# Sparse attention in an adaLN block: the selection mask moves from TensorE products to minima on VectorE

### Which function is being tuned?

```python
# per head, n = 2048 tokens, blocks of 64, nb = 32, SEL = 8, WIN = 64
k_cmp = k.reshape(b, nb, BS, H, HD).mean(axis=2)
s_cmp = einsum('bnhd,bmhd->bhnm', q, k_cmp) * scale
p_cmp = softmax(where(cmp_mask, s_cmp, -1e30))
o_cmp = einsum('bhnm,bmhd->bnhd', p_cmp, v_cmp)
imp = p_cmp + 2.0 * cur_blk
sel = top_k(imp, SEL)[1]
blk_sel = one_hot(sel, nb).sum(-2) > 0
slc_mask = blk_sel[..., idx // BS] & causal
s_full = einsum('bnhd,bmhd->bhnm', q, k) * scale
o_slc = einsum('bhnm,bmhd->bnhd', softmax(where(slc_mask, s_full, -1e30)), v)
swa_mask = causal & (idx[:, None] - idx[None, :] <= WIN)
o_swa = einsum('bhnm,bmhd->bnhd', softmax(where(swa_mask, s_full, -1e30)), v)
o = o_cmp * g_cmp + o_slc * g_slc + o_swa * g_swa
```

### Which lines change?

The "W" slots go; 18 slots a head are left. The scores come out of TensorE unmasked. After the exponential, VectorE takes the minimum of `P` and a mask that is 0 for what is hidden and 2^127 for what is kept. Where a slot holds a diagonal block, VectorE first copies the band of the sliding window out of `P` (a minimum into `PW`) and then cuts the diagonal block with `tri`. The selection mask has one row per key block of 64 in `T_sb`; SyncE copies each row to 64 partitions of `M_sb` (8 buffers), a pair of transfers for each piece of a slot. `P_sb` has 8 buffers in place of 4. `SC` moves to slot 14 and both `T` to slot 17, other small tiles and the buffers of some weights move too.

```diff
@@ SyncE
+        def load_mask(h, p):
+            g, segs = SLOTS[p]
+            gs = h * NSL + p
+            if gs >= NM:
+                e.wait_ge(pm_rdy, gs - NM + 1)
+            for (c, q0, wd, c0) in segs:
+                for k in range(2):
+                    row = 32 + 2 * c + k
+                    src = T_sb[row:row + 1, h % 2, g * 512 + q0:g * 512 + q0 + wd]
+                    e.dma_start(out=M_sb[64 * k:64 * k + 64, gs % NM, c0:c0 + wd],
+                                in_=src.unsqueeze(1).broadcast_to([1, 64, wd])
+                                ).then_inc(m_ld[gs % NM], 16)
+        def masks_ahead(h):
+            e.wait_ge(f_evA, ACT_NO[("T", h, 0)])
+            for p in range(5):
+                load_mask(h, p)
+            e.wait_ge(f_evA, ACT_NO[("T", h, 1)])
+            for p in range(5, NM):
+                load_mask(h, p)
...
+            for p in range(NM, NSL):
+                load_mask(h, p)
+                for i in swaps.get(p - NM + 3, ()):
+                    swap(3 * (h + 1) + i)
@@ TensorE, scores
-            if kind == "D":
-                for (c, q0, wd, c0) in segs:
-                    qs = slice(g * 512 + q0, g * 512 + q0 + wd)
-                    diag = c < 8 and c >= 4 * g
-                    end = c0 + wd == 512
-                    mm = e.matmul(sb[:, c0:c0 + wd], eexp[:, c * 128:(c + 1) * 128],
-                                  T_sb[:, h % 2, qs], start=False, stop=end and not diag)
-                    if diag:
-                        mm = e.matmul(sb[:, c0:c0 + 128], ident, tri, start=False, stop=end)
@@ VectorE
+        def band(h, p):
+            k, gs = p % 5, h * NSL + p
+            P = P_sb[gs % NP]
+            e.wait_ge(p_rdy, gs + 1)
...
+            if k == 0:
+                e.tensor_tensor(PW[:, 0, 0, :], heads(P, p), own, ALU.min).then_inc(pw_rdy, 1)
+                e.tensor_tensor(heads(P, p), heads(P, p), tri, ALU.min).then_inc(tri_k, 1)
...
+        def select(h, p):
+            gs = h * NSL + p
+            b = gs % NM
+            P = P_sb[gs % NP]
+            m_val[b] += 32 * len(SLOTS[p][1])
+            e.wait_ge(m_ld[b], m_val[b])
...
+            e.tensor_tensor(P, P, M_sb[:, b, :], ALU.min).then_inc(pm_rdy, 1)
...
             for p in range(NSL):
                 gs = h * NSL + p
-                if p in WSEQ:
-                    e.wait_ge(p_rdy, gs + 1)
-                    which = 0 if p == 0 else 1
-                    e.tensor_tensor(P_sb[:, gs % 4, :], P_sb[:, gs % 4, :], swam[:, which, :],
-                                    ALU.mult).then_inc(pw_rdy, 1)
+                if p in BAND:
+                    band(h, p)
+                for q in MASK_AT.get(p, ()):
+                    select(h, q)
@@ the order
+PV_AT = {3: [("W", 0), ("W", 1)], 4: [("W", 2), ("W", 3)], 5: [("W", 4), ("D", 0), ("D", 1)],
+         6: [("D", 2), ("D", 3)], 7: [("D", 4)],
...
+MASK_AT = {}
+for _p in range(NSL):
+    MASK_AT.setdefault((2, 3, 4, 4, 5, 6, 7, 8)[_p] if _p < 8 else _p, []).append(_p)
+NP, NM = 8, 8
```

More of the change, by code:

```diff
@@ L21 @@
 CUR = 4194304.0
-KEYOFF = -32768.0
+KEEP = 2.0 ** 127
 EPS = 1e-5
@@ L70, in _consts_for_parity @@
     gen = np.concatenate([B1, B2, B1, B2], 1)
-    c["swam"] = np.concatenate([first, gen], 1).astype(BF)
-    c["tri"] = (KEYOFF * (tk > tq).astype(np.float32)).astype(BF)
+    c["swam"] = (KEEP * np.concatenate([first, gen], 1)).astype(BF)
+    c["tri"] = (KEEP * (tk <= tq).astype(np.float32)).astype(BF)
     return c
@@ L119, in _slots @@
     for g in range(2):
[L120 to L126, removed]
         c0 = 4 * g
         for o in (0, 8):
-            out.append(("D", g, [(o + c0, 0, 512, 0)]))
+            out.append((g, [(o + c0, 0, 512, 0)]))
         for o in (0, 8):
-            out.append(("D", g, [(o + c0 + 1, 128, 384, 0), (o + c0 + 3, 384, 128, 384)]))
-        out.append(("D", g, [(c0 + 2, 256, 256, 0), (8 + c0 + 2, 256, 256, 256)]))
+            out.append((g, [(o + c0 + 1, 128, 384, 0), (o + c0 + 3, 384, 128, 384)]))
+        out.append((g, [(c0 + 2, 256, 256, 0), (8 + c0 + 2, 256, 256, 256)]))
         if g == 1:
@@ L141 @@
 NSL = len(SLOTS)
[L142 to L150, removed]
+LAST_OF_G = {max(i for i, s in enumerate(SLOTS) if s[0] == g): g for g in range(2)}
+BAND = {5 * g + k: [(jl, a, 8 * a + jl) for jl, a in b]
+        for g in range(2) for k, b in enumerate([[(0, 0)], [(0, 1)], [(1, 0), (3, 0)],
+                                                 [(1, 1), (3, 1)], [(2, 0), (2, 1)]])}
+BSEQ = {p: k for k, p in enumerate(sorted(BAND))}
+TRI_SEQ = {p: k for k, p in enumerate(p for p in sorted(BAND) if BAND[p][0][1] == 0)}
+PV_AT = {3: [("W", 0), ("W", 1)], 4: [("W", 2), ("W", 3)], 5: [("W", 4), ("D", 0), ("D", 1)],
[5 rows of a table added]
+G_END = {0: 7, 1: 19}
+MASK_AT = {}
+for _p in range(NSL):
+    MASK_AT.setdefault((2, 3, 4, 4, 5, 6, 7, 8)[_p] if _p < 8 else _p, []).append(_p)
+NP, NM = 8, 8
 N_MM = {"Q": 16, "K": 16, "V": 64}
@@ L159 @@
 LATE_V = [("V", H - 1, 1), ("V", H - 1, 3)]
-LATE_SLOTS = 6
+LATE_SLOTS = 5
 def _long_tiles(h):
@@ L177, in _small_at @@
     n = h + 1
[L178 to L181, removed]
+    at = {1 if h < H - 1 else LATE_SLOTS + 1: [("VC", h, 0)], 11: [("OT", h, 0)]}
+    if h < 12:
+        at[3] = [("MG", h, 0)]
+        at[9] = [("MG", h, 1)]
     if h >= 1:
@@ L184, in _small_at @@
     if n < H:
-        at[16] = [("SC", n, 0)]
-        at[20] = [("T", n, 0)]
-        at[21] = [("T", n, 1)]
+        at[14] = [("SC", n, 0)]
+        at[17] = [("T", n, 0), ("T", n, 1)]
     return at
-MG_OF = [("MG", c // 5, 0 if c % 5 < 3 else 1) for c in range(64)]
+MG_OF = [("MG", c * 24 // 64 // 2, c * 24 // 64 % 2) for c in range(64)]
 MG_BLOCKS = {t: [c for c in range(64) if MG_OF[c] == t] for t in MG_OF}
@@ L292 @@
 UP_NO = {u: k for k, u in enumerate(UP_ORDER)}
-MOD_SLOT = [i % 8 for i in range(32)] + [i % 4 for i in range(64)]
+MOD_SLOT = [i % 8 for i in range(32)] + [(0, 1, 8, 9)[i % 4] for i in range(64)]
 MOD_AFTER = {3: 0, 6: 1, 9: 2, 12: 3, 15: 4}
@@ L335, in build_nc @@
     x_ld = [sem(f"x_ld{i}") for i in range(4)]
-    wm_ld = [sem(f"wm_ld{i}") for i in range(8)]
+    wm_ld = [sem(f"wm_ld{i}") for i in range(10)]
     w_ld = [sem(f"w_ld{i}") for i in range(2)]
     sw_ld = [sem(f"sw_ld{i}") for i in range(2)]
+    m_ld = [sem(f"m_ld{i}") for i in range(NM)]
     wo_ld = [sem(f"wo_ld{i}") for i in range(NDC)]
@@ L393, in build_nc @@
     swp = V_(B + 53376, [128, 2, 1024], BF16)
-    P_sb = V_(B + 57472, [128, 4, 512], BF16)
+    P_sb = [V_(B + 57472 + 1024 * i if i < 4 else DD + 4096 + 1024 * i, [128, 512], BF16)
+            for i in range(NP)]
     Tin = V_(B + 61568, [128, 8, 128], BF16)
@@ L420, in build_nc @@
     t_sb = V_(SC0 + 8448, [128, 4, 128], F32)
+    PW = V_(SC0 + 10496, [128, 4, 2, 128], BF16)
     SM = SC0 + 12800
@@ L431, in build_nc @@
     clsc = V_(SM + 960, [128, 48], F32)
+    tsc = V_(SM + 1152, [128, 1], F32)
     x_sb = V_(C, [128, 4, D], F32)
@@ L437, in build_nc @@
     WM_OFF = [DD + 16384 + 4096 * i for i in range(4)] + [B + 45184, B + 28672, B + 49280, B + 53376]
+    WM_OFF += [C + 12288, C + 28672]
     wm_sb = [V_(o, [128, NDC, 128], BF16) for o in WM_OFF]
-    wo_sb = [V_(DD + 16384 + 4096 * dc if dc < 4 else A + 4096 * dc, [128, NDC, 128], BF16)
-             for dc in range(NDC)]
+    WO_OFF = [DD + 16384, DD + 20480, A, A + 4096] + [A + 4096 * dc for dc in range(4, NDC)]
+    wo_sb = [V_(o, [128, NDC, 128], BF16) for o in WO_OFF]
     x2 = V_(B, [128, NDC, OT], F32)
@@ L451, in build_nc @@
     gel = V_(SC0 + 10240, [128, 2, 512], BF16)
-    ones = V_(SC0 + 12288, [128, 128], BF16)
+    ones = V_(SC0 + 12544, [128, 128], BF16)
     act_lo = V_(A, [128, 32, OT], BF16)
@@ L480, in sync_program @@
             load_x(t)
-        for dst, src in ((cos, cos_c), (sin, sin_c), (eexp, eexp_c), (tri, tri_c), (am, am_c),
+        for dst, src in ((cos, cos_c), (sin, sin_c), (tri, tri_c), (am, am_c),
                          (cmpadd, cmpadd_c), (curadd, curadd_c),
@@ L486, in load_xo, with swap @@
             e.dma_start(out=x2[:, dc, :], in_=xoT[:, dc, :]).then_inc(xo_ld[dc], 16)
+        def swap(p):
+            h, i = p // 3, p % 3
+            second = ("Q", h, 1) if i == 0 else ("K", h, 2 * i - 1)
+            e.wait_ge(f_evA, ACT_NO[second])
+            if p >= 2:
+                e.wait_ge(rope_done, p - 1)
+            e.dma_start(out=swp[0:64, p % 2, :], in_=raw[64:128, p % 2, :]
+                        ).then_inc(sw_ld[p % 2], 16)
+            e.dma_start(out=swp[64:128, p % 2, :], in_=raw[0:64, p % 2, :]
+                        ).then_inc(sw_ld[p % 2], 16)
+        def load_mask(h, p):
[17 more added lines that the diff above has]
+                load_mask(h, p)
+        for i in range(3):
+            swap(i)
+        masks_ahead(0)
         for h in range(H):
-            if h == H - 1:
+            if h == H - 2:
                 e.wait_ge(f_full, F_NO[("V", H - 2, 3)] + 1)
@@ L493, in sync_program @@
```

(122 more changed lines are left out.)

23 lines of the change are left out of this document (7 added, 16 removed), and 4 rows, old and new, of the table PV_AT.

### What does the profiler show before the change?

One profiled execution on the slowest core, in us unless ns is written; L12 is line 12 of the kernel. 1 busy time (PEld: TensorE's weight loads), 2 busy tenths in 40 slices (PEclk: granted clock), 3 DMA queues, 4 the chain that ended last, 5 costly groups with the idle time before them and its releaser, 6 DMA issues.

```text
span 2518.6 us, 43449 instructions; the slowest of 8 cores (2508.2 to 2518.6 us)
## 1 busy us (share of the span) xinstructions
PE 2381.6 (95%) x17616; PEld 1325.1 (53%) x17616; DVE 603.0 (24%) x1366; ACT 525.9 (21%) x888; POOL 138.0 (5%) x261
## 2 busy tenths in 40 slices
PE   2468999999999999999999999999999999999999
PEld 2345776676777666644444444444444444444444
DVE  5624333343433334326300000001100000000000
ACT  4402333333333343335200000000000000000000
POOL 1011000000001000100000000000000000000000
PEclk9978999999999999999999999999999999999999
DMA  9977445545444531492443444434343439545520
GB/s 232 237 137 126 82 88 94 101 85 105 90 86 87 109 75 48 97 232 87 84 84 70 82 75 76 81 70 84 69 82 71 80 73 172 122 102 122 114 66 34
DMA packets 60144, 252.57 MB, mean 100 GB/s; under 512 B 7728, under 2 KB 8240, under 8 KB 45616
## 3 DMA queue, kind: packets, MB, share of 16 engines
q0 software_dynamic: 37008, 184.76, 41.5%
q1 hardware_dynamic: 22944, 65.03, 7.9%
HBM read 405.15 MB, written 16.78 MB: 168 GB/s over the span
## 4 chain that ended last, share of the span: by engine, by line
PE 84%; DMA 9%; DVE 4%; issue 1%; ACT 1%; SPq 0%; DVEq 0%; ACTq 0%; POOL 0%; POOLq 0%
PE PS L928 35%; PE PS L944 18%; PE PS L627 10%; PE PS L641 7%; DMA ARENA<-ARENA 4%; PE PS L721 4%; DMA ARENA<-xtok 3%; PE PS L814 2%; PE PS L853 2%; PE PS L822 2%; DMA ARENA<-wmod 2%; PE PS L699 1%; DVE ARENA L1153 1%; PE PS L774 1%; DVE ARENA L1144 1%
## 5 line engine op out<-in xcount | busy, mean ns | idle before, releaser
L928 PE MATMUL PS<-ARENA 128*128 128x512 bf16 x4096 | 886.1, 379 | 3.5 <-DVE ARENA L1347 3.5
L928 PEld LDWEIGHTS PS<-ARENA 128*128 128x128 bf16 x4096 | 401.1, 98 | 488.3 <-issue 6.5
L944 PE MATMUL PS<-ARENA 128*128 128x512 bf16 x2048 | 442.2, 379 | 0.0
L627 PE MATMUL PS<-ARENA 128*128 128x512 bf16 x1440 | 345.7, 381 | 0.0
L944 PEld LDWEIGHTS PS<-ARENA 128*128 128x128 bf16 x2048 | 200.4, 98 | 241.6
L1022 ACT ACTIVATE ARENA<-PS 128x512 bf16<-128x512 f32 x352 | 210.5, 598 | 465.9 <-PE PS L822 310.2
L1347 DVE TENSOR_TENSOR ARENA<-ARENA,PS 128x512 bf16<-128x512 bf16 x128 | 87.9, 688 | 775.7 <-ACT ARENA L1072 775.7
L641 PE MATMUL PS<-ARENA 128*128 128x128 bf16 x4096 | 257.1, 220 | 0.0
L1072 ACT ACTIVATE ARENA<-PS 128x512 bf16<-128x512 f32 x128 | 76.4, 598 | 784.1 <-PE PS L928 783.7
L641 PEld LDWEIGHTS PS<-ARENA 128*128 128x128 bf16 x4096 | 238.3, 98 | 2.8 <-issue 0.6
L627 PEld LDWEIGHTS PS<-ARENA 128*128 128x128 bf16 x1440 | 132.9, 98 | 129.3 <-issue 3.1
(11 more groups left out here) (106 smaller groups left out, 1264.2 us busy)
## 6 DMA issues: line engine op xcount, KB each, us to landing
ARENA<-wu POOLq DMA_DIRECT2D x64, 1024.0 KB, 7.8
ARENA<-wmod POOLq DMA_DIRECT2D x96, 512.0 KB, 12.1
ARENA<-wl POOLq DMA_DIRECT2D x32, 1024.0 KB, 9.1
ARENA<-wqkv POOLq DMA_DIRECT2D x48, 512.0 KB, 9.6
ARENA<-xtok SPq DMA_DIRECT2D x16, 1024.0 KB, 18.0
ARENA<-ARENA SPq DMA_DIRECT2D x96, 128.0 KB, 3.2
ARENA<-wo POOLq DMA_DIRECT2D x16, 512.0 KB, 21.4
ARENA<-xoT SPq DMA_DIRECT2D x16, 512.0 KB, 12.6
```

Source lines behind the costliest of these rows:

```text
L627: mm = e.matmul(bank(F_BANK[t]), wqkv_sb[:, n % 2, part, dc, :], hT[:, dc, i * 512:(i + 1) * 512], start=(dc == 0), stop=(dc == NDC - 1))
L928: mm = e.matmul(bank(2 * ((k + 2) % 4) + proj), wu_sb[:, hc % 4, proj, dc, :], h2[:, hf, dc, :], start=(dc == 0), stop=(dc == NDC - 1))
L944: mm = e.matmul(bank((2 * dc + hf + 4) % 8), wl_sb[u % 8][:, hl, :], act_at(part * 32 + hl)[:, hf * 512:(hf + 1) * 512], start=(part == 0 ...
```

### How fast was the old version?

| | before |
|---|---|
| median of 3 runs | 2524.61 us (2522.39 to 2526.63) |
| profiled execution | 2520.1 us, span 2518.6 us on its slowest core |
| TensorE matmul busy | 2381.6 us, 95% of the span |
| VectorE / ScalarE busy | 603.0 us / 525.9 us |
| exponentials, 128x512 (L1022) | 352, 598 ns each |
| band product, 128x512 on VectorE (L1281) | 426 ns each |
| swap, 128 KB within SBUF | 96, 3.2 us from issue to landing (median) |

### What was predicted before the run?

The prediction took TensorE to set the pace in the heads: 86 us saved in 16 heads, less some 12 us for closer waits, with transfers adding nothing, left about 2450 us, in a range of 2420 to 2960 us.

### Did it help?

The kernel now needs 19.0% more time.

The changed kernel takes 1.1899 times as long as the kernel before (95% interval 1.1873 to 1.1925). The two times that go into this are 3000.8 and 3007.2 us, against 2525.6 us; two executions in which one die's cores ran at a lower granted clock, at 3186 and 3296 us, are left out. A head, from its third swap to the next head's third swap, took 54.6 us before and takes 84.4 us now. Behind the heads nothing changed: from the first store to DRAM (at 1568.5 us, before at 1088.8 us) to the end it is 1430.8 us, and was 1429.8 us.

A forecast was written before the change was run, and what follows sets the result against it.

The forecast's parts named there:

- The side: Whether the whole kernel gets faster, stays the same or gets slower: chances 0.50, 0.04 and 0.46.
- The likeliest case: Whole kernel: work leaving TensorE in the heads makes it faster, about 2450 us, with a chance of 0.50.
- the products that leave TensorE: Heads: selection products, diagonal products and separate band scores go, 5.4 us a head, 86 us in 16 heads.
- nothing new would make TensorE wait: Heads: condition under which work taken from TensorE, busy 99.76 of 100 us, is worth its full time.
- The rival: Heads: 64 readings of one partition go one after another; a head takes 72 us, kernel about 2840 us; slower had 0.46.
- The 2 us: Mask transfers in a head: assumed queue time of each of 36 half masks, between 1.4 and 3.2 us.
- The head of 52 to 53 us: Head length before the change: 53 us from 48 starts of L500 in 831 us; 52 us in the slower case.
- Issuing fits: SyncE in the heads: 48 more issues a head at 461 to 592 ns, about 25 us, fit in 53 us.
- The gain: Heads: time saved by taking matmuls off TensorE, 86 us in 16 heads, less some 12 us.
- the 12 us that were taken off the gain for closer waits: Heads: allowance for the block ranking's three slots before its transposed mask and the last head's few gap fillers.

### Why was the prediction wrong?

**The side.** The likeliest case was 2450 us, faster, with 0.46 for slower and a range to 2960 us; about 3004 us was measured. That case took 86 us off for the products that leave TensorE and held that nothing new would make TensorE wait; it put the mask transfers at nothing. This is the step that failed. The changed kernel took 3004 us, and with no mask transfers 2503 and 2508 us, so the masks cost some 500 us. The main cause is that each half mask (a row of the selection, copied to 64 partitions, 64 KB) is read from one SBUF partition 64 times over: with the same transfers read from 64 partitions the kernel took 2657 and 2665 us, so some 340 of the 500 us go with that reading alone.

**The rival and its size.** The prediction named this way to the other side: readings of one partition go one after another, so that each of the 36 half masks of a head holds the queue, at an assumed 2 us; a head then takes 72 us and the kernel about 2840 us. The mechanism was right, and its weight was too low. The 2 us came out too, by luck, as they were chosen between two bounds with no row for them: in the changed kernel a head's masks were under way for 68 us, 1.9 us for each half mask. What failed in this sum is that a head would last no longer than its masks. After a head's last mask packet no mask moved for 16.4 us on average, so that a head took 84 us. In this pause the last swap of the next head's rotations, issued behind the last masks, and then the ranking came before the next selection could be copied. With the swaps issued on ScalarE's own queue, and the masks read from one partition as before, the pause fell to 3.3 us, a head to 70 us and the kernel to 2783 us, near the rival's 2840 us. (The head of 52 to 53 us that the prediction started from was 54.6 us, from swap to swap.)

The 1.9 us are a mean of unlike parts. With no weight load near, a half mask whose row lay in the same four neighbouring partitions as the row before it (32 to 35, 36 to 39 and so on) ended 2.4 us after it (median of 124 cases), though the two rows are different partitions; where the row lay in another four, it ended 0.9 us after it (median of 27). By this count it is the four that are slow together, and not the one partition. No run tried this by itself. Beside weight loads, at the beginning of a head, the masks were slow with either source: a transfer of 48 KB took 11.1 us to land, and 10.5 us when read from 64 partitions.

The Trainium skill, page "SBUF — State Buffer", section "Door 1", gives about 27 GB/s for one port. The trace agrees where rows of the same four follow one another: 53 packets of 1,024 bytes started in 2 us, 27 GB/s, and from 64 partitions 192 packets. The prediction quoted this figure, with 2.4 us for a half mask and more than 3000 us for the kernel by it, but rested on 2 us; over a whole head the trace has 1.9 us, and the time came to 3004 us only with the pause added.

**Issuing fits.** The prediction held that SyncE's 48 further issues, about 25 us a head, were no limit. That was right as far as the main cause goes: with the masks read from 64 partitions and the same issues, the kernel lost 340 us. The size was too low: the issues took 53 us a head in the changed kernel, and 34 us with the quicker masks. The chain of waits puts 21% of the span on the mask issues, but the same issue took 0.6 us in the median and up to 5.9 us when slow transfers stood ahead of it, 3.0 us at most when the masks were read from 64 partitions.

**What stands behind the masks.** The prediction did not see that the rotation's swaps (two copies within SBUF for each of three rotations a head) go through the same queue behind the masks, and that VectorE, working in program order, holds the combination and the next minima back until the swap has come. Waiting for swaps is not new, with 297 us in the kernel before and 323 us now; new is that TensorE's products wait for what VectorE does behind it. In one head VectorE waited 4.6, 6.4 and 5.0 us for masks and then 12.8 us for a swap. With the swaps on ScalarE's queue alone the kernel took 2783 us, 221 us less; with the masks read from 64 partitions as well, 2620 us, only 44 us less than with that reading alone. So the wait behind the masks was costly mostly because the masks were slow.

**The gain.** The sum of 86 us for the products that leave TensorE was about right as work: without mask transfers TensorE was busy for 2307.8 us, 74 us less than the 2381.6 us before, with some of it at the lower clock. As time it was wrong. A second step failed here, the 12 us that were taken off the gain for closer waits: without any mask transfer the kernel took 2503 and 2508 us, some 16 us less than the 2521 us before and not surely less, so some 70 us of the 86 were given back. The trace shows where. A product of the window's band meets the combination on VectorE, which is held up by the first rotation's wait for its swap: TensorE stalls 2.5 us in a head, and the granted clock, at its upper level of 2.4 GHz before, falls to 1.2 GHz for part of the next 7 us (mean 0.76 in that window). Between 300 and 950 us, some 12 heads, TensorE stood idle for 52.7 us in place of 11.4 us, at a mean clock of 0.98 in place of 1.00; by these numbers that is an estimated 4 to 5 us a head, some 70 us in 16. That this order of the slots is the cause is read from the trace; no run tried another order. As built, even with masks at no cost, the change would have been worth next to nothing.

**What stays open.** With the masks read from 64 partitions and the swaps on ScalarE's queue, 2620 us were still 115 us over the kernel without masks. The trace shows where VectorE still waits for masks: at the beginning of a head, while the next head's weights are loaded, the 16 and 48 KB transfers took a median of 11 us to land, against 3 us for those of 64 KB. In stretches of 2 us there (718 to 734 us of one head), 78 to 92 weight packets of 4,096 bytes started beside 73 to 132 mask packets of any size, completions counted, so that a transfer of 64 packets and 16 completions took about 2 us whatever its bytes. But SyncE also issues 34 transfers one behind another there, 29 us in a head. No run took the two apart.

The Trainium skill, page "DMA: Bandwidth & Descriptors", section "Queues, rings and completion order", says that a DMA engine goes round its queues packet by packet, a packet being there several descriptors. The like counts above fit that as far as they go: whether the trace's packets are those of the page, no run here shows.

### What carries over to other kernels?

Before a copy from one SBUF partition to many replaces work on TensorE, count its bytes against the rate of a few neighbouring partitions (27 GB/s here, 2.4 us for 64 KB), not against the kernel's mean DMA rate, and look at what waits behind it in the same queue: here the swaps behind the masks made a head 14 us longer. Where TensorE is busy without a gap, taking work from it pays only if the new order has no new gap: a stall of 2.5 us a head, with other waits and the lower clock behind it, ate nearly all of 5.4 us. A long issue in the chain of waits can be a full queue; change the source or the size of the transfers before you blame the issuing engine.

### What was not expected of the hardware?

Rows of four neighbouring partitions were read as slowly as one row: 2.4 us from the end of one half mask to the end of the next, against 0.9 us when the next row lay in another four. Mask packets of 1,024 bytes with no weight packet near took some 330 ns on average when all of a transfer came from one partition, and 63 ns from 64 partitions; beside weight packets the difference was only some 145 to 53 ns. Transfers of 16 KB, in 64 pieces of 256 bytes, took longer to land than those of 64 KB (12.1 against 7.5 us): they are issued while weights are loaded, and there the 48 KB transfers took as long (11.1 us). And one execution, with the masks read from 64 partitions, had matmuls of 512 columns at 1,109 ns for the usual 379 ns on its slowest core with a recorded clock of 1.00; the next execution of the same kernel was back at the usual time, and no run explains it.
